# Routed experts: pairs of tiles of one expert, with the up product in three fp32r passes

### What does this kernel compute?

```python
shared_out = _expert(x, shared_up[0], shared_down[0])
probs = softmax(x @ router_w); top_k_prob, top_k_idx = top_k(probs, 2)
for e in range(8):
    h = gelu(x @ routed_up[e])            # 128 -> 512
    y = h @ routed_down[e]                # 512 -> 128
    routed_out = routed_out + gates[..., e:e + 1] * y
return shared_out + routed_out + x
```

### What was edited?

25 pairs of full tiles of one expert come first, then 21 single tiles. In a pair, the activations and the expert's up weights are each split into a high part (rounded to fp32r, ScalarE) and a low part (the rest, VectorE), and the up product is three fp32r passes over the pair's 256 columns. The down product stays in fp32, one for each tile. Four tables take the place of two: pairs 0 to 7, 8 to 15, 16 to 24, and the single tiles. There are still 8 input buffers, now 4 for pairs of tiles, and 11 slot scatters in the first 24 tiles. The single tiles run as before. Cut to its core:

```diff
-EARLY = 24
+PAIRS = (8, 16, 25)
+MATES = PAIRS[-1]
+ALONE = SLOT_TILES - 2 * MATES
+NP = 4
 # SyncE
-        def slot_loop(lo, hi):
-            with sp.Fori(lo, hi) as i:
-                for n in range(NX):
-                    sp.wait_ge(sc_y[n % 4], 16 * (2 * i - 1 + n // 4))
-                    load_slots(i * NX + n, n)
+        def load_pair(p, m):
+            row = sp.value_load(toffi[0:1, bass.ds(p, 1)], min_val=0, max_val=E * REG - 2 * P)
+            for a in range(2):
+                sp.dma_start(xr[2 * m + a][:, :], slots[bass.ds(row + a * P, P), :]).then_inc(ld_xr[2 * m + a], 16)
+        def pair_again(i, m):
+            for n in (2 * m, 2 * m + 1):
+                sp.wait_ge(sc_y[n % 4], 16 * (2 * i - 1 + n // 4))
+            load_pair(i * NP + m, m)
 # GpSimd
-        for t in range(2 * NX):
+        for t in range(3 * NX):
             rows_out(t, t % NX)
-            if t % 3 < 2 and IN_LOOP + t - t // 3 < 2 * NT:
-                scatter(IN_LOOP + t - t // 3)
+            if t % 2 == 0 and IN_LOOP + t // 2 < 2 * NT:
+                scatter(IN_LOOP + t // 2)
 # ScalarE
+        def w_high(p, q):
+            e = act.value_load(texpi[0:1, bass.ds(p, 1)], min_val=0, max_val=E - 1)
+            if not (isinstance(p, int) and p < 2):
+                act.wait_ge(s["up_ps"], 2 * p - 2)
+            act.activation(wst_hi[q], wup[:, bass.ds(e * FF, FF)], ACT.Copy).then_inc(s["wq_ok"], 1)
+        def rows_high(p, q):
+            act.wait_ge(s["xr_ps"], 2 * p + 2)
+            act.activation(xp_hi[q], bank[q][:, 0:2 * P], ACT.Copy).then_inc(s["xhi_ok"], 1)
+        def pair_step(p, q, more=True):
+            rows_high(p, q)
+            if not (isinstance(p, int) and p == 0):
+                gelu_pair(p - 1, 1 - q)
+                if more:
+                    w_high(p + 1, 1 - q)
 # TensorE
+        def up_pair(p, q):
+            pe.wait_ge(s["wst_ok"], 2 * p + 2)
+            pe.wait_ge(s["xrT_ok"], 2 * p + 2)
+            for c in range(FC):
+                b, k = c // 2, slice(c * P, (c + 1) * P)
+                if c % 2 == 0 and not (isinstance(p, int) and p == 0):
+                    pe.wait_ge(s["hT_ok"], 2 * p - 1 + b)
+                u = bank[2 + b][:, (c % 2) * 2 * P:(c % 2 + 1) * 2 * P]
+                mm(u, wst_hi[q][:, k], xp_hi[q], start=True, stop=False)
+                mm(u, wst_lo[q][:, k], xp_hi[q], start=False, stop=False)
+                m = mm(u, wst_hi[q][:, k], xp_lo[q], start=False, stop=True)
+                if c % 2 == 1:
+                    m.then_inc(s["up_ps"], 1)
+        def pair_step(p, m, i):
+            if not (isinstance(p, int) and p < 2):
+                turn_pair(p, m, i)
+            if not (isinstance(p, int) and p < 1):
+                up_pair(p - 1, (m - 1) % 2)
+            if not (isinstance(p, int) and p < 2):
+                down_pair(p - 2, m % 2)
 # VectorE
+        def w_low(p, q):
+            e = dve.value_load(texpi[0:1, bass.ds(p, 1)], min_val=0, max_val=E - 1)
+            pause(dve, s["wq_ok"], 5 + p, s["passed_dve"])
+            tt(wst_lo[q], wup[:, bass.ds(e * FF, FF)], wst_hi[q], ALU.subtract).then_inc(s["wst_ok"], 2)
+        def rows_low(p, q):
+            dve.wait_ge(s["xhi_ok"], 2 * NG + 2 + p)
+            tt(xp_lo[q], bank[q][:, 0:2 * P], xp_hi[q], ALU.subtract).then_inc(s["xrT_ok"], 2)
+        def pair_step(p, m, i):
+            known = isinstance(p, int)
+            rows_low(p, m % 2)
+            if not known or p >= 2:
+                t, n = 2 * p - 4, 2 * m - 4
+                y_out(t, n, t // 4 if known else 2 * i + n // 4)
+            if not known or p >= 1 and p + 1 < MATES:
+                w_low(p + 1, (m + 1) % 2)
+            if known and p + 1 == MATES:
+                w_out(2 * MATES, 0)
+            if not known or p >= 2:
+                y_out(t + 1, n + 1, (t + 1) // 4 if known else 2 * i + (n + 1) // 4)
 # VectorE, tables, between the shared expert's pieces
         x2_low(4)
+        first_table()
 ...
-        early_table()
+        second_table()
         x2_low(7)
         base(4)
-        late_table()
+        third_table()
         base(5)
+        alone_table()
         base(6)
```

More of the change, by code:

```diff
@@ L26 @@
 SLOT_TILES = FILL_TILES - 1
-EARLY = 24
+PAIRS = (8, 16, 25)
+MATES = PAIRS[-1]
+ALONE = SLOT_TILES - 2 * MATES
+ENTRIES = MATES + ALONE
+NP = 4
 IN_B = 21
 IN_LOOP = IN_B + 32
-LATE = SLOT_TILES - EARLY
 ROW = D + 2
@@ L195, in decoder_layer @@
     io_128 = sb("io_128", [1, NT])
-    io_full = sb("io_full", [1, NT])
-    io_tau = sb("io_tau", [1, LATE])
+    io_full = sb("io_full", [1, NT // 2])
+    io_tau = sb("io_tau", [1, ALONE])
     io_reg = sb("io_reg", [1, E])
@@ L212, in decoder_layer @@
     more = sb("more", [1, E])
[L213 to L218, removed]
+    tau0 = sb("tau0", [1, ALONE])
+    tcmp = sb("tcmp", [1, ALONE, E])
+    texp = sb("texp", [1, ALONE])
+    texpi = sb("texpi", [1, ENTRIES], I32)
+    toff = sb("toff", [1, ALONE])
+    toffi = sb("toffi", [1, ENTRIES], I32)
     prefill = x2T[:, 0:DUMP * ROW].rearrange("p (b r) -> p b r", r=ROW)
@@ L225, in decoder_layer @@
     xrT = cT[0][:, 0:2 * P].rearrange("p (a d) -> p a d", a=2)
-    wst = prob[:, 0:2, :]
+    wst = [a[:, :, :].rearrange("p a b -> p (a b)") for a in (decay, cmat)]
+    wst_hi, wst_lo = ([w[:, 4 * q:4 * q + 4, :].rearrange("p a b -> p (a b)") for q in range(2)] for w in (wq_hi, wq_lo))
+    xp_hi, xp_lo = ([w[1][:, q * 2 * P:(q + 1) * 2 * P] for q in range(2)] for w in (xT_hi, xT_lo))
     x2_hi, x2_lo = ([w[:, 4 * n:4 * n + 4, :].rearrange("p a b -> p (a b)") for n in range(2)] for w in (wq_hi, wq_lo))
@@ L229, in decoder_layer @@
     hT = prob[:, 2:4, :]
+    hTp = prob[:, :, :].rearrange("p (q b) (c a d) -> p q b c a d", q=2, c=2, a=2)
     y0, y1, fin = (a[:, :].rearrange("p (t d) -> p t d", d=D) for a in (wup, wdn, x2T))
@@ L334, in _, with pair_loop, load_alone @@
                 context(g + 5)
-        def load_slots(t, n):
-            row = sp.value_load(toffi[0:1, bass.ds(t, 1)], min_val=0, max_val=E * REG + (SLOT_TILES - 1) * P)
-            sp.dma_start(xr[n][:, :], slots[bass.ds(row, P), :]).then_inc(ld_xr[n], 16)
-        def slot_loop(lo, hi):
-            with sp.Fori(lo, hi) as i:
-                for n in range(NX):
-                    sp.wait_ge(sc_y[n % 4], 16 * (2 * i - 1 + n // 4))
-                    load_slots(i * NX + n, n)
+        def load_pair(p, m):
[6 more added lines that the diff above has]
+            load_pair(i * NP + m, m)
+        def pair_loop(lo, hi):
+            with sp.Fori(lo, hi) as i:
+                for m in range(NP):
+                    pair_again(i, m)
+        def load_alone(t):
+            n = t % NX
+            sp.wait_ge(sc_y[n % 4], 16 * (2 * (t // NX) - 1 + n // 4))
+            row = sp.value_load(toffi[0:1, t - MATES:t - MATES + 1], min_val=0, max_val=E * REG + (SLOT_TILES - 1) * P)
+            sp.dma_start(xr[n][:, :], slots[bass.ds(row, P), :]).then_inc(ld_xr[n], 16)
         sp.wait_ge(s["toff_ok"], 1)
@@ L348, in _ @@
             sp.wait_ge(scat[b], 16 * 2 * RT)
-        for n in range(NX):
-            load_slots(n, n)
+        for m in range(NP):
+            load_pair(m, m)
         sp.wait_ge(s["cnt_ok"], 1)
@@ L354, in _ @@
             sp.dma_start(slots[bass.ds(row, P), :], slots[E * REG + e * P:E * REG + e * P + P, :]).then_inc(s["st_pad"], 16)
-        slot_loop(1, EARLY // NX)
+        pair_loop(1, PAIRS[0] // NP)
         sp.wait_ge(s["toff_ok"], 2)
-        sp.wait_ge(s["st_pad"], 16 * E)
[L359 to L364, removed]
+        sp.wait_ge(scat[NR - 2], 16 * 2 * RT)
+        pair_loop(PAIRS[0] // NP, PAIRS[1] // NP)
+        sp.wait_ge(s["toff_ok"], 3)
+        sp.wait_ge(scat[NR - 1], 16 * 2 * RT)
+        pair_loop(PAIRS[1] // NP, MATES // NP)
+        pair_again(MATES // NP, 0)
+        sp.wait_ge(s["toff_ok"], 4)
+        sp.wait_ge(s["st_pad"], 16 * E)
+        for t in range(2 * MATES, SLOT_TILES):
+            load_alone(t)
         for n in range(4):
@@ L417, in _ @@
         st(pool.iota(io_reg[:, :], [[REG, E]], base=0, channel_multiplier=0, allow_small_or_imprecise_dtypes=True))
-        st(pool.iota(io_full[:, :], [[P, NT]], base=P - 1, channel_multiplier=0, allow_small_or_imprecise_dtypes=True))
-        st(pool.iota(io_tau[:, :], [[1, LATE]], base=0, channel_multiplier=0, allow_small_or_imprecise_dtypes=True))
+        st(pool.iota(io_full[:, :], [[2 * P, NT // 2]], base=2 * P - 1, channel_multiplier=0, allow_small_or_imprecise_dtypes=True))
+        st(pool.iota(io_tau[:, :], [[1, ALONE]], base=0, channel_multiplier=0, allow_small_or_imprecise_dtypes=True))
         st(pool.iota(cum[:, 0, :], [[REG, E]], base=0, channel_multiplier=0, allow_small_or_imprecise_dtypes=True))
@@ L575, in rows_out @@
                                     yr[n % 4][:, :], None).then_inc(sc_y[n % 4], 16)
-        for t in range(2 * NX):
+        for t in range(3 * NX):
             rows_out(t, t % NX)
```

(164 more changed lines are left out.)

### Where does the old version spend its time?

How to read it: one execution, slowest core, us unless ns; L and a number is a source line. 1 busy time by engine, 2 the same in 40 slices (tenths; PEclk the granted TensorE clock), 3 DMA queues, 4 the chain that set the end, 5 groups by cost and what they waited for, 6 DMA issues and landing times.

```text
span 475.4 us, 15314 instructions
## 1 busy us (share of the span) xinstructions
PE 452.9 (95%) x5214; PEld 384.1 (81%) x5215; DVE 309.9 (65%) x1002; ACT 278.1 (58%) x624; POOL 184.2 (39%) x209
## 2 busy tenths in 40 slices
PE   8999999999998999999998999999999999999984
PEld 6688888888877767676767999999999999999731
DVE  5578888888878578888965476345444444445256
ACT  5678777867675989978678853133322323333236
POOL 5522022107200111117576555477755555555400
PEclk9999999999989999998898999999999999999999
DMA  5342315800000052112121213323222222222186
GB/s 145 90 126 63 93 53 128 220 3 2 3 25 24 23 186 62 45 45 63 58 63 58 68 35 80 84 73 82 85 85 66 67 64 64 72 63 62 56 304 205
DMA packets 47880, 37.98 MB, mean 80 GB/s; under 512 B 5457, under 2 KB 41185, under 8 KB 47825
## 3 DMA queue, kind: packets, MB, share of 16 engines
q1 hardware_dynamic: 43072, 28.10, 21.3%
q0 software_dynamic: 4320, 8.92, 5.2%
q10 hardware_dynamic: 432, 0.20, 0.2%
HBM read 19.30 MB, written 16.34 MB: 75 GB/s over the span
## 4 chain that ended last, share of the span: by engine, by line
PE 64%; DVE 18%; ACT 8%; issue 5%; DMA 3%; SPq 1%; DVEq 1%; POOL 0%; ACTq 0%; POOLq 0%
PE bank L1323 14%; PE bank L1333 14%; PE bank L1283 6%; DVE negmax L1454 2%; DVE prob L1451 2%; PE bank L1007 2%; PE bank L954 2%; PE bank L997 2%; PE bank L956 2%; PE bank L955 2%; DVE tkr L1445 2%; PE pair L1315 2%; PE bank L1160 2%; DMA wdn<-routed 2%; PE pair L977 1%
## 5 line engine op out<-in xcount | busy, mean ns | idle before, releaser
L894 ACT ACTIVATE prob<-bank 128x512 f32<-128x512 f32 x71 | 42.4, 598 | 104.8 <-PE bank L1323 103.1
L574 POOL DMA_INDIRECT routed<-zbuf x71 | 72.7, 1024 | 56.4 <-DVE zbuf L1807 46.0
L1333 PE MATMUL bank<-wdn,prob 128*128 x568 | 78.2, 281 | 0.2 <-issue 0.2
L1323 PE MATMUL bank<-cT,prob 128*128 128x128 f32 x568 | 76.3, 277 | 0.6 <-DVE cT L1794 0.4
L1323 PEld LDWEIGHTS bank<-cT,prob 128*128 128x128 f32 x568 | 68.9, 192 | 2.9 <-DVE prob L1801 1.3
L1333 PEld LDWEIGHTS bank<-wdn,prob 128*128 128x128 f32 x568 | 68.9, 191 | 1.0 <-issue 0.3
L1801 DVE COPY prob<-wup 128x512 f32 x71 | 30.5, 430 | 45.8 <-issue 23.3
L1807 DVE TENSOR_SCALAR zbuf<-bank,zbuf 128x128 f32<-128x128 f32 x71 | 24.9, 351 | 28.1 <-PE bank L1333 27.1
L471 POOL DMA_INDIRECT slots<-zbuf,slot x32 | 31.5, 986 | 18.8 <-PE bank L1283 5.9
L471 POOL DMA_INDIRECT slots<-tkr,slot x32 | 31.7, 990 | 14.0 <-PE bank L1283 5.7
L461 POOL TENSOR_TENSOR hlw<-hst,lnw 128x512 f32<-128x512 f32 x8 | 10.2, 1280 | 62.6 <-ACT hst L784 62.6
(11 more groups left out here) (281 smaller groups left out, 992.9 us busy)
## 6 DMA issues: line engine op xcount, KB each, us to landing
slots<-x2T SPq DMA_DIRECT2D x8, 585.0 KB, 5.2
zbuf<-slots SPq DMA_DIRECT2D x71, 65.0 KB, 1.9
tkr<-in_x SPq DMA_DIRECT2D x8, 256.0 KB, 3.1
cs<-in_ctx SPq DMA_DIRECT2D x8, 256.0 KB, 2.8
wup<-in_L_ffn_routed_up SPq DMA_DIRECT2D x1, 2048.0 KB, 8.6
zbuf<-tkr SPq DMA_DIRECT2D x8, 256.0 KB
wup<-routed SPq DMA_DIRECT2D x8, 256.0 KB, 3.3
wdn<-routed SPq DMA_DIRECT2D x8, 256.0 KB, 4.2
```

The source lines that it names most:

```text
L574: pool.indirect_dma_start(routed, bass.IndirectOffsetOnAxis(ap=xr[n][:, :].bitcast(I32)[:, DEST:DEST + 1], axis=0), yr[n % 4][:, :], None) ...
L894: act.activation(hT[:, n % 2, :], bank[2 + n % 2][:, :], ACT.Gelu).then_inc(s["hT_ok"], 1)
L1323: m = mm(bank[2 + n % 2][:, c * P:(c + 1) * P], wst[:, n % 2, c * P:(c + 1) * P], xrT[:, n % 2, :], start=True, stop=True)
L1333: m = mm(bank[6 + n % 2][:, 0:D], hT[:, n % 2, c * P:(c + 1) * P], wdn[:, bass.ds(e * (FC * D) + c * D, D)], start=(c == 0), stop=(c == FC ...
```

### How fast was the old version?

| | us |
|---|---|
| median of 3 runs | 478.38 |
| the profiled execution, its own time | 477.58 |
| its span in the profile | 475.4 |
| TensorE busy, whole span | 452.9 (95%) |
| VectorE, ScalarE, GpSimd busy | 309.9, 278.1, 184.2 |
| expert loop: first transpose to last down product | 303.5 to 446 |
| from 335 to 415 us: TensorE, VectorE, ScalarE, GpSimd busy of each 20 us | 20.0, 9.7, 5.9, 10.5 to 13.5 |

### What was expected?

The prediction took the expert loop as bound by TensorE, with the change adding stalls for buffers. It summed 478.4 - 10 + 41 + 5 = 514 us, taken as 511 for overlap, range 494 to 528.

### Faster or slower?

The kernel now needs 13.6% more time.

The changed kernel took 543.88 us (median of 10 runs, 540.5 to 545.28); the kernel before took 478.1 us (10 runs, 476.71 to 480.67). The ratio is 1.136, with a 95% interval of 1.1325 to 1.1392: the change cost 65.8 us. The profiled execution took 543.4 us, with a span of 541.7 us.

The account below looks back on a forecast made before the run.

Parts of the forecast that it names:

- The gain in TensorE's work: Expert loop on TensorE: a pair takes 3.4 us instead of 3.8 for two tiles, saving some 10 us over 25 pairs.
- The return of a buffer: Ring of eight input buffers: 4.8 us from scaling to landed scatter, 1.9 us load, 0.6 us more, together 7.3 us.
- VectorE's order: End of a pair: the second y waits on VectorE behind a weight's low half; part of the 0.6 us allowed.
- The stall: Pairs from the fifth on: waiting for buffers costs about 1.95 us a pair, 21 times, 41 us.
- 3 us in all: Pairs during which slot scatters still share GpSimd: 3 us added.
- the sum of the return and one pair's work: Ring of four pairs: 7.3 us return plus 3.4 us pair makes 10.7 us for two steps, 5.35 us a pair.
- the 5 us allowed for scatters, single tiles and tables: Outside the stalls: 3 us for slot scatters on GpSimd, 2 us for the change to single tiles and extra tables.
- The 3 us taken off for overlap: Whole kernel: part of the latency may overlap, so 511 us was taken instead of the summed 514.
- The sentence on the other side: Ring of buffers: scatter and load return within a step, nothing stalls, 468 us; faster was given 0.06.

### Why was the prediction right in kind and wrong in size?

The prediction was 511 us, with a range of 494 to 528; 543.88 us were measured. The main cause of the outcome is the one it named: with 8 buffers filled and emptied in pairs, a pair's buffers must be scaled, scattered to DRAM and loaded again within one step, and they can't. With 16 buffers and nothing else of the work changed, the kernel took 466.8 us instead of 543.9, and the idle time ahead of the pairs' transposes fell from 49.1 to 0.9 us.

- That the loss is not in the arithmetic was right. With one fp32 product in place of the three fp32r passes, and 8 buffers, the kernel took 546.7 us.
- The gain in TensorE's work was put at 10 us (3.4 us a pair instead of 3.8 for two tiles), by the three fp32r passes. The 3.4 was right: with 16 buffers a pair took 3.44 us. That this kernel was 9.9 us faster than the one before is in part luck. Two tiles had not taken 3.8 us but 3.92 in the mean, as some steps took 2.0 to 2.3 us instead of 1.89 (from 350.88 to 353.22, for one); why is open. With 16 buffers and one fp32 product in place of the three passes the pairs took 3.73 us each, and the kernel was already 7.2 us faster than before (469.5 against 476.7 us). The passes gave 2.7 us more by the medians (the runs overlap), 3.8 us in the pair stage of the traces; 3.0 us of what they save were lost again in waits behind the slot scatters.
- The return of a buffer was put at 7.3 us after the down product. In the late pairs it is 432.07 - 424.64 = 7.4 us, but this, too, is in part luck. At half clock the first tile's product is done well before the second's, and its y is scaled 1.1 us before the pair's work ends. With the clock held at 1.00 by useless products it was 0.6 us (389.59 and 390.19), and the return took 7.8 to 8.1 us (390.19 to 397.97, 401.59 to 409.68). Not VectorE's order but GpSimd sets the second y behind the first: the two scatters start 1.7 us apart (424.64 and 426.35). The stall was put at 3.9 us in two steps, 41 us in all, and measured 49.1 us of idle time ahead of the transposes. The last five stalls were shorter than that, 3.5 us each; the first six, with slot scatters on GpSimd between the results, took 5.3 us each, where 3 us in all had been allowed. Two pairs took 14.75 us there (from 317.91 to 376.92, 4 turns) and not 13.7.
- The step that failed was the sum of the return and one pair's work, "so two steps take 7.3 + 3.4 = 10.7 us". Two steps took 13.7 us. The 3.4 us assumed full clock; what the stall does to the clock was put at nothing. Every stall, 11 of them and some 3.3 to 5.6 us long, was followed by a granted clock of 0.50 to 0.60, and a whole pair at that clock takes 6.2 us: 6.2 + 7.4 = 13.6. The 2.8 us that a stalled pair takes longer are missing from the sum, over 11 turns up to 31 us. Not all of it is lost, as at half clock the return starts earlier against the end of the pair: with the clock held at 1.00 two steps took 11.5 us, so the clock costs 2.2 of the missing 3.0 us, and the other 0.8 us is the return at full clock (7.8 to 8.1 us) and a pair's 3.6 us from its second transpose. The other terms came close: the 8 us by which the stalls were underrated are mostly covered by the 5 us allowed for scatters, single tiles and tables. The 3 us taken off for overlap (514 to 511) went the wrong way.
- That the idle time is the cause of the low clock was shown by filling it: with four useless products ahead of each stalled pair the clock stayed at 1.00 in the late turns, two pairs took 11.5 us, and the kernel took 526.0 us, 16.5 us less than without them although TensorE had 38 us more to do.
- The sentence on the other side, 468 us if the return fits into the time left for it, describes what the kernel did with 16 buffers (466.8 us); with 8 it did not come about.

The whole loss of 65.8 us can then be split: 9.9 us gained (taken over from the kernel with 16 buffers), 49.1 us of idle time, and the remaining 26.6 us (65.8 + 9.9 - 49.1) for pieces at half clock. The last is a remainder and no measurement. The useless products took 2.2 us out of each late turn, which would be some 24 us over 11 turns; in the whole kernel they took out 16.5 us, as the clock still fell behind the first stalls.

The Trainium skill describes this pattern on the page "TensorE: Matmul & The Clock Gate", in the section "HAM oscillation — how this bites in real kernels": a loop in which TensorE waits for a DMA between short bursts of work starts each burst at the gated clock, so a wait is paid once as idle time and again as slow work. This trace agrees: 0.96 to 1.00 before and in the stall, 0.51 and 0.52 in the pair behind it.

### What carries over to other kernels?

When a loop takes two tiles at a time from the same number of buffers, count the steps between the last use of a buffer and its next need, and compare them with the measured way of the data (here 7.4 to 8.1 us against one step of 3.4 us; before it had five steps of 1.9 us). If the way is longer, the lack is shared between the steps, and the stall's price is the idle time plus the work behind it at half clock. Only once the ring was deep enough (16 buffers) was the kernel faster than before, and then another wait, behind the slot scatters on GpSimd, took part of the gain.

### What did the runs show of the hardware?

- A stall of 3.3 us (TensorE busy for 0.03 us from 428.20 to 431.50 us) was enough for the next pair to run at 0.51 of the clock, and so were all 11. Shorter gaps can do it too: with useless products in the stalls TensorE was idle for 1.2 and 0.7 us around one transpose at 318 us, and for 1.5 and 0.8 us at 333 us, and the stretches behind showed 0.76 and 0.73. Gaps of 1.7 and 0.2 us at 348 us and of 0.3 and 0.5 us at 409 us were followed by 1.00.
- Twelve fp32r passes over 256 columns, three for each 128 weight columns, cost 0.12 us each, 1.43 us for 512 x 256 outputs; the four fp32 products that do the same cost 0.43 us each, 1.73 us. Three passes in place of one product thus save 0.3 us a pair.
- With 8 buffers the second indirect scatter of a pair, of 128 rows, landed 2.23 to 2.25 us after its record on GpSimd began, in every turn and at either clock of TensorE; with the load behind it (1.8 to 2.8 us), these two DMAs are more than half of the 7.4 us. With 16 buffers two on the chain of waits took 2.4 and 3.2 us.
